# Graph attention: each transpose of the probabilities between the high-part and the low-part matmul of a block

## The diff under test

The transposes of a unit are no longer issued as four in a row ahead of the mix. In a round that mixes a unit, block k of the unit to transpose is transposed between the high-part and the low-part matmul of block k being mixed. All waits of the transposes come ahead of that mix. In a round that mixes nothing the four stay in a row; in the round that mixes units 0 and 1 they stand in the mix of unit 1. Number and operands of the instructions are the same.

```diff
@@ -476,7 +476,7 @@
                 off, g = back_t(j, r, T_LAG)
                 i = 2 * j + off
                 if not exists(i):
-                    return
+                    return None
                 if first(i) and g in (0, 2):
                     pe.wait_ge(xT_split, 3 + g // 2)
                     pe.wait_ge(xwT_split, 3 + g // 2)
@@ -484,25 +484,35 @@
                     pe.wait_ge(probs_ready, QUARTERS * i + g // 2 + 1)
                 if g >= 3 or not first(i):
                     pe.wait_ge(low_ready, UNITS * i + g - (2 if g >= 3 else 4 if g == 2 else 1))
-                for k in range(BLOCKS):
-                    m = g * BANK + k * P
-                    last = nc.tensor.transpose(trans_ps[:, g % 3, P * k:P * k + P], probs[:, off % 2, m:m + P],
-                                               ident[:, :])
-                last.then_inc(transposed, 1)
-
-            def mix(j, r):
+                return g, off % 2
+
+            def turn_block(unit, k):
+
+                if unit is None:
+                    return
+                g, s = unit
+                m = g * BANK + k * P
+                last = nc.tensor.transpose(trans_ps[:, g % 3, P * k:P * k + P], probs[:, s, m:m + P], ident[:, :])
+                if k == BLOCKS - 1:
+                    last.then_inc(transposed, 1)
+
+            def transposes_and_mix(j, r):
+
                 off, g = back_t(j, r, MIX_LAG)
                 i = 2 * j + off
                 if not exists(i) or g == 0:
+                    unit = transposes(j, r)
+                    for k in range(BLOCKS):
+                        turn_block(unit, k)
                     return
                 if g == 1:
 
                     if not first(i):
                         pe.wait_ge(y_ready, i)
-                    mix_unit(i, 0)
-                mix_unit(i, g)
-
-            def mix_unit(i, g):
+                    mix_unit(i, 0, None)
+                mix_unit(i, g, transposes(j, r))
+
+            def mix_unit(i, g, unit):
                 if first(i):
                     pe.wait_ge(xparts_ready, g // 2 + 1)
                     if g == 0:
@@ -526,12 +537,11 @@
                     scores(j, r)
                     if isinstance(j, int) and j == 0 and r in (1, 3):
                         make_xT(2 + r // 2)
-                    transposes(j, r)
                     if isinstance(j, int) and j == PAIRS and r == 10:
                         pe.wait_ge(flag_cleared, 1)
                         pe.wait_ge(flag_local, 1)
                         nc.tensor.transpose(score_ps[:, 0, 0:P], flag_wide[:, :], ident[:, :]).then_inc(flag_turned, 1)
-                    mix(j, r)
+                    transposes_and_mix(j, r)
 
             over_pairs(pe, pair, peeled=2)
```

## The computation

```python
def _L0_gnn_ref(hidden, adj, W, b):          # hidden 4096 x 128, adj 4096 x 4096 int32
    hw = hidden[None, :, :] * W[:, None, :]
    e = jnp.einsum('knd,md->knm', hw, hidden) + b[:, None, None]
    e = jax.nn.leaky_relu(e, negative_slope=0.2)
    alpha = jnp.where(adj == 1, e[0], neg)   # neg = -9e15
    ...
    alpha = jax.nn.softmax(alpha, axis=-1)
    return alpha @ hidden

x = _layernorm(x + _L0_gnn_ref(x, adj, L0_gnn_W, L0_gnn_b), axis=-1)
```

## Baseline

| | |
|---|---|
| median of 3 runs | 500.05 us (500.04 to 501.59) |
| profiled execution | 499.57 us, span 497.7 us |
| TensorE matmuls busy | 467.0 us (94% of the span) |
| TensorE weight loads busy | 358.0 us (72%) |
| ScalarE busy | 440.9 us (89%) |
| VectorE busy | 419.0 us (84%) |
| GpSimd busy | 382.6 us (77%) |
| mean granted TensorE clock | 0.996 of full speed |

### Its profile

One profiled execution on the slowest core, in us unless ns is written; L12 is line 12 of the kernel. 1 busy time (PEld: TensorE's weight loads), 2 busy tenths in 40 slices (PEclk: granted clock), 3 DMA queues, 4 the chain that ended last, 5 costly groups with the idle time before them and its releaser, 6 DMA issues.

```text
span 497.7 us, 12917 instructions
## 1 busy us (share of the span) xinstructions
PE 467.0 (94%) x3891; PEld 358.0 (72%) x3891; DVE 419.0 (84%) x859; ACT 440.9 (89%) x559; POOL 382.6 (77%) x327
## 2 busy tenths in 40 slices
PE   5968899999999999999999999999999999999973
PEld 4435667777777777777777777777777777777763
DVE  3988878898888889989888898888888988888883
ACT  4777889999999999999999999999999999999982
POOL 1656878888789888888888888879888888898710
PEclk9999999999999999999999999999999999999998
DMA  7962334443334444433344444333444433330000
GB/s 229 365 250 63 127 157 171 175 173 107 117 134 170 174 169 174 157 121 101 147 174 174 169 174 154 103 124 146 174 174 169 174 134 120 120 153 5 6 7 16
DMA packets 14353, 71.52 MB, mean 144 GB/s; under 512 B 1792, under 2 KB 9984, under 8 KB 9984
## 3 DMA queue, kind: packets, MB, share of 16 engines
q1 hardware_dynamic: 13664, 71.31, 39.5%
q10 hardware_dynamic: 672, 0.00, 0.1%
HBM read 69.21 MB, written 2.10 MB: 143 GB/s over the span
## 4 chain that ended last, share of the span: by engine, by line
issue 47%; POOL 33%; PE 9%; DVE 3%; ACT 3%; POOLq 2%; DMA 2%; DVEq 0%; SPq 0%; ACTq 0%
POOL mask L330 18%; POOL probs L336 12%; PE work_ps L516 2%; PE work_ps L489 2%; DMA x<-in_x 2%; POOL var_eps L341 1%; PE work_ps L518 1%; DVE probs L835 1%; PE work_ps L411 1%; POOL row_max L353 1%; ACT probT_hi L675 1%; ACT probs L664 1%; ACT relu L646 1%; POOL rstd L344 1%; DVE probT_lo L788 1%
## 5 line engine op out<-in xcount | busy, mean ns | idle before, releaser
L336 POOL TENSOR_TENSOR probs<-probs,relu 128x1024 f32<-128x1024 f32 x93 | 220.3, 2369 | 68.2 <-ACT relu L646 66.2
L516 PE MATMUL work_ps<-xparts,probT_hi 128*128 128x257 f16 x1024 | 196.0, 274 | 5.8 <-DVE probT_lo L788 3.1
L788 DVE SCALAR_TENSOR_TENSOR probT_lo<-work_ps,probT_hi 128x512 f16<-128x512 f32 x256 | 175.1, 684 | 24.9 <-ACT probT_hi L675 19.5
L518 PE MATMUL work_ps<-xparts,probT_lo 128*128 128x129 f16 x1024 | 184.0, 218 | 0.0
L675 ACT ACTIVATE probT_hi<-work_ps 128x512 f16<-128x512 f32 x256 | 151.9, 593 | 27.1 <-PE work_ps L489 15.7
L489 PEld LDWEIGHTS work_ps<-ident,probs 128*128 128x128 f32 x1024 | 126.5, 140 | 54.1 <-issue 4.4
L489 PE MATMUL work_ps<-ident,probs 128*128 128x128 f32 x1024 | 153.6, 273 | 5.5 <-ACT probs L664 5.0
L330 POOL TENSOR_SCALAR mask<-adj 128x1024 bf16<-128x1024 int32 x128 | 135.9, 1063 | 17.7 <-DMA adj<-in_adj 15.3
L664 ACT ACTIVATE probs<-probs,shift 128x1024 f32<-128x1024 f32 x128 | 146.2, 1142 | 1.9 <-DVE shift L816 1.7
L646 ACT ACTIVATE relu<-probs,relu_bias 128x1024 f32<-128x1024 f32 x124 | 141.7, 1143 | 2.2 <-DVE chunk_max L835 1.5
L835 DVE CUSTOM_DVE_ANT_0 probs<-score_ps,mask,chunk_max 128x1024 f32<-128x1024 f32 x93 | 118.4, 1273 | 0.0
(11 more groups left out here) (66 smaller groups left out, 205.8 us busy)
## 6 DMA issues: line engine op xcount, KB each, us to landing
adj<-in_adj SPq DMA_DIRECT2D x30, 2048.0 KB, 7.7
adj<-in_adj SPq DMA_DIRECT2D x4, 1024.0 KB, 10.5
x<-in_x SPq DMA_DIRECT2D x4, 512.0 KB, 10.5
out<-normed SPq DMA_DIRECT2D x32, 64.0 KB, 1.5
w_col<-in_L_gnn_W ACTq DMA_DIRECT2D x1, 2.0 KB, 4.7
b_all<-in_L_gnn_b ACTq DMA_DIRECT2D x1, 2.0 KB, 7.2
```

The costliest lines, as they stand in the source:

```text
L336: nc.gpsimd.tensor_tensor(part, part, relu[:, c % 2, :], ALU.add).then_inc(leaky_ready, 1)
L516: nc.tensor.matmul(mixed_ps[:, 0:2 * D + 1], hi, xparts[:, m, 0:2 * D + 1], start=(m == 0), stop=False, skip_group_check=True)
L518: last = nc.tensor.matmul(mixed_ps[:, D:2 * D + 1], lo, xparts[:, m, D:2 * D + 1], start=False, stop=(m == TILES - 1), skip_group_check=True)
L788: nc.vector.scalar_tensor_tensor(out=probT_lo[:, g % 4, :], in0=trans_ps[:, g % 3, :], scalar=PROB_SCALE, in1=probT_hi[:, g % 4, :], op0=A ...
```

## On the chip

The edit cost 6.4% of the run time.

The changed kernel takes 532.68 us (median of 4 runs, 531.14 to 533.77) against 500.11 us: 1.064 times as long, 95% interval 1.060 to 1.068. The forecast was 518 us with a range to 527 us. The profiled execution, from which all rows are, took 533.77 us, the slowest of the four; against the 499.57 us of the one before it is 34.2 us longer.

What follows compares the result with a forecast made beforehand. It took TensorE to bound the stretch, with a slackless chain through ScalarE, GpSimd and VectorE back to it; about 29 tiles times 0.61 us, 17.7 us, gave 518 us, between 508 and 527 us.

Steps and rivals of the forecast that it cites:

- the one term that was priced: Each mixing round: the transposes' signal to ScalarE comes 0.61 us later, arriving whole once a tile; about 29 tiles, 17.7 us.
- the earlier start of the mix: In its round the mix starts 0.44 us earlier and wants its low part that much sooner; can add a little.
- the tiles at both ends of the kernel: First and last tiles: no cost of their own named; the sum was about 29 tiles times 0.61 us.
- TensorE itself: Mix and transposes on TensorE: no matmul or weight load added or dropped, no price for alternating kinds, nothing gained or lost.
- The strongest way to the faster side: Transposes' f32 weight load hidden, step 0.11 to 0.06 us: up to 51 us gained, near 490 us after waits; faster 0.08.
- The way that was forecast: ScalarE's high copy, its relu, GpSimd's rstd, VectorE's offset, masked scores, TensorE's next scores: no slack, 0.61 us passes whole.
- The round that mixes two units: A tile's first mixing round: the signal to ScalarE comes more than 0.61 us later; no size given.

## Looking back

### Why the prediction was wrong

The direction held, and so did the size of the one term that was priced, 0.61 us a tile. The sum was half of what came, for two steps: the earlier start of the mix was written off as "a little" and cost 7.6 us, and the tiles at both ends of the kernel were put at nothing and cost 9.5 us. Neither alone would have taken the time past 527 us; together they did. A tile's period alternates, 14.46 and 14.06 us before, 15.34 and 14.95 us after; these are the longer and the shorter tiles below.

**TensorE itself: no gain, no loss. Right.** The prediction took the step of a transpose and of a block of the mix as unchanged. A block with its transpose takes 0.28 us from high matmul to high matmul after, and 0.17 us plus 0.11 us before. With the four transposes in a row behind the whole mix, where no transpose separates a high from a low part, the kernel took 535 us (one run), no less than the changed kernel's 533 us.

The strongest way to the faster side was that the f32 weight load paced the four transposes in a row. The step of 0.11 us is the same behind a high matmul, so the load did not pace it. The trace has 143 ns for such a weight load against 98 ns for an f16 one. The Trainium skill ("TensorE: Matmul & The Clock Gate", section "Weight-path perf modes — Fast Weight Load (FWL) and DoubleRow") says that the fast weight load is on when the number of weights is 128 and the type is not FP32. The trace agrees with that in direction: the f32 load is the slower one, yet it is hidden.

**The later signal costs 0.61 us a tile. Right in size, but one of its two ways was not seen.** In a mixing round the last transpose starts 0.61 us later, and ScalarE's high copy waits for it. The way that was forecast: the relu behind that copy holds GpSimd, GpSimd's rstd holds VectorE's offset, and the masked scores behind it hold TensorE's next scores. With only the last of the four transposes moved to its late place, and the others ahead of the mix, the longer and the shorter tiles both took 0.61 us longer than before (the kernel 522 us). With rstd taken out of that chain by computing it one step earlier, the same kernel took 510 us, the waits for rstd fell from 33 us to 1 us, and TensorE no longer waited at those scores. The waits for rstd were 33.5 us before the change too; it is their end that came later.

The other way leads past rstd: VectorE's low part waits for the high copy itself, 1.05 us in a shorter tile of the changed kernel and 0.45 us before, and the masked scores, y and so the mix of units 0 and 1 come behind it. With rstd early this way was left, 0.37 or 0.47 us of gaps in a tile. In the changed kernel it sets the shorter tiles by itself, as TensorE has no gap at the masked scores there.

The size is shown by three kernels whose mix stands ahead of the last transposes: with the signal 0.11, 0.61 and 0.67 us late a tile took 0.37, 0.88 and 0.96 us longer. The round that mixes two units, for which the prediction expected "more", added nothing that shows: with the transposes back in a row there a tile still took 0.87 us longer.

**The earlier mix "can add a little". This step failed.** The mix now starts 0.44 us earlier in its round, and nothing fills the time until its inputs come. Before, four transposes stood between the scores and the mix; VectorE's low part, which starts 0.23 us after the masked scores are done (290.86 to 291.09) and takes 0.68 us, was ready by then. Without them the mix wants it 0.65 us after the scores start and waits 0.24 us. That holds in the longer tiles. In the shorter ones it is the wait for y that grew; over the kernel it went from 2.4 us to 20.0 us. So a steady tile is 0.88 us longer, not 0.61 us: 0.27 us times 28 tiles is 7.6 us, by difference to the kernel with one transpose late, whose mix starts only 0.11 us earlier. Two runs show the term. With the transposes in a row behind the first high matmul the signal is only 0.11 us late, and a tile still took 0.37 us more, 0.26 us beyond the signal. With VectorE's low part ahead of two small instructions on the maximum, the changed kernel's longer tiles lost the gap and 0.25 us; the shorter ones did not move, as the wait for y holds them.

In those shorter tiles the two effects meet at one wait. Before, y starts 0.78 us after the tile's transposes that stand alone (those of unit 2), and the mix of units 0 and 1 starts 0.27 us later than y would have let it:

```profile
296.94 0.60 PE L489 MATMUL work_ps<-ident,probs 128*128 128x128 f32 x4
```

```profile
297.72 0.35 DVE L892 SCALAR_TENSOR_TENSOR y<-work_ps,inv_sum,y_hi 128x128 f32<-128x128 f32 x1
```

(TensorE's and VectorE's timeline of before.) After, y starts 1.48 us behind those transposes (300.62 to 302.10), 0.70 us later than before, and the mix is wanted 0.44 us earlier: 0.70 + 0.44 - 0.27 is 0.87 us, and the gaps there measure 0.13 + 0.73 us.

**The ends of the kernel. Not priced: the second step that failed.** The first two tiles add 5.1 us and the last two 4.4 us, 9.5 us of the 34.2 us of the span; four steady tiles would have added 3.5 us. In tile 0 the waits of the mix now stand ahead of transposes that ScalarE needs:

```profile
44.75 0.37 PE L526 MATMUL work_ps<-xparts,probT_hi 128*128 128x257 f16 x1 [3.48 <-DVE probT_lo L798]
```

TensorE did nothing for 3.48 us, and its granted clock fell to 0.50 of full speed (1.2 GHz instead of 2.4 GHz) from 44 to 50 us; before, it was 1.00 there. Tile 0 came 4.1 us late. With VectorE's low part ahead of its two small instructions on the maximum, TensorE stood just as long at the same place,

```profile
43.81 0.27 PE L526 MATMUL work_ps<-xparts,probT_hi 128*128 128x257 f16 x1 [3.48 <-DVE probT_lo L798]
```

its clock stayed at 1.00 there, and tile 0 came 0.6 us late. So about 3.4 of the 4.1 us go with the half clock and not with the wait itself, an estimate from these two executions. That kernel had its half clock in tile 1 instead, which added 2.7 us. In the last tiles no scores fill the rounds, so each late signal is a wait: ScalarE waited 8.9 us for TensorE in the last 68 us, and 3.6 us in the last 68 us before. The ends differ from one execution to the next: the four runs of the changed kernel lie between 531.1 us (mean clock 0.991) and 533.8 us (0.987), and the rows are from the slowest.

**The main cause.** TensorE's work is the same and its order is worse for the others: the transposes, whose result ScalarE and behind it VectorE and GpSimd wait for, end 0.61 us later in each round, and that alone is 0.61 us of the 0.88 us a tile (17.1 of 34.2 us). The mix, which now comes first, gains nothing by being early and waits for its low part and for y (7.6 us). The rest are the tiles at both ends (9.5 us), some 3.4 us of it by the estimate above with the half clock in tile 0.

**Rivals.** That TensorE stands at the mix's waits with transposes in hand is true but explains little: with the transposes put back ahead of the wait for y in the round where it is longest, that wait lost 0.5 us, a tile still took 0.87 us longer, and the kernel took 531 us, within the spread of the changed kernel; TensorE waited in the next rounds instead, since rstd was still late.

### What to carry to other kernels

Reordering independent instructions on the busiest engine was free for that engine here and not for the others: for each result ask how much later it ends and who goes round the loop with it, by every way that leads back (the first reader of the result as well as the longest chain), and for each instruction that moves up whether its inputs are there. Keep work that others wait for in a row and early, and let work that needs late inputs stand behind it as filler. When a wait is filled, look at the period of the loop, not at that wait, and price the first and last tiles apart.

### What the runs showed of the hardware

A transpose of an f32 block between two f16 matmuls took the same 0.11 us as in a row of four; no price for the change of kind could be seen. TensorE's granted clock fell to half once in the first two tiles of the profiled execution of every kernel that was run here but the one before, each time in or behind a stretch in which TensorE was partly or wholly idle. The length of a wait alone doesn't tell when it falls: the changed kernel waited 3.48 us for a low part up to 44.75 us, and the clock went to 0.50; with VectorE's low part ahead of the maximum TensorE waited the same 3.48 us up to 43.81 us, and the clock stayed at 1.00. The Trainium skill ("TensorE: Matmul & The Clock Gate", section "What's actually happening") ties the granted clock to how busy TensorE has been of late. The rows agree with that in kind, as each fall came with idle time; the two equal waits show that it did not follow from one wait by itself.
